# A feed-forward and attention kernel: attention row 0 prepared inside the first feed-forward's chunks, chunk 1's expert weights loaded ahead of the attention weights

## The chip, the cores and the metric

One core of a Trainium2 chip. The metric is the device time of one execution in microseconds (us), median of several runs. The engines are TensorE (PE), VectorE (DVE), ScalarE (ACT), GpSimd (POOL) and SyncE (SP, which only issues DMAs here).

## What is computed

4096 tokens of 128 numbers (16 sequences of 256) go through three residual layers, each on the layer-normed x. The first and the third are the same mixture-of-experts feed-forward (16 experts of width 64, the 4 best within the 2 best of 4 groups, and a shared expert of width 128); the second is a linear attention with 16 heads of 8 and 64 exponential random features. All in float32.

```
y_e = jnp.einsum('enm,emh->enh', silu(x @ w_gate) * (x @ w_up), w_down)
ffn = jnp.einsum('ne,enh->nh', combine, y_e) + (silu(x @ sw_gate) * (x @ sw_up)) @ sw_down
feature(x) = exp(einsum('bhnd,fd->bhnf', x, rf) / sqrt(64) - norm(x))
out = q' @ (k'^T v) / (q' . sum(k') + 1e-6);   attn = out @ w_out^T + b_out
x = x + 0.5 * ffn(layernorm(x)); x = x + attn(layernorm(x)); x = x + 0.5 * ffn(layernorm(x))
```

## The kernel before

X stays in SBUF. Every engine has its own program, written out in order by hand; semaphores with fixed counts are the only links between them. No scheduler moves anything.

**Feed-forward** (`ffn`, 8 chunks of 512 tokens, 9 blocks of 128 hidden units). Block j of a chunk is, on TensorE, the gate product of block j+1 (into pG), the up product of block j (into pU or pC) and the down of block j-3 (added up in pY), each in three matmuls of 128x512 (`three_passes`, L1222 to L1224), since values are split into a high and a low part. ScalarE takes the silu (L649), VectorE multiplies up by silu (L965) and by the token's expert weight cw (L971, gives `gated`), ScalarE copies the high part (`hi_part`), GpSimd makes the low part (`lo_part`, L479), and the down follows. So a chunk's last three downs come in the next chunk. Beside this run the next chunks' normalisation, transposes and routing. In block 3 ScalarE copies pY to y_sb, in block 4 TensorE transposes it into bank T0, in block 5 VectorE adds it to X. Chunk 0, the last three for VectorE and the last two for the others are written out; those between are a loop.

The expert weights of a chunk (cwt) go to DRAM and come back spread over the partitions as cw, by SP: `spread_weights(f)`, one write (L375) and eight loads of 256 KB (L384).

**Attention** (`row`, 16 rows of 256 tokens, written out for rows 0 and 1). A row needs its x normalised and transposed, the query-key-value product of two matmuls (L1407, one each in banks T0 and T1), the q and k values split and stacked with their norms (`qk_hi`, `qk_lo`, `squared_norms`, `norms`, `norm_parts`, `stack_dup`, `v_copy`), four stack transposes (L1414), copies to qk_r, four k units (L1439 twice), the kv product (L1462), four q units and the output. Within row a stand the k and q stack transposes of row a+1 and the product of row a+2.

For row 0 this is done within chunk 7 (`before_attention`: transposes in blocks 2 and 5, the product in block 3, and TensorE waits for both v copies) and after it: the three last downs, then ScalarE's norms with their table load (L676, L700, L702), the stack transposes, y's transposes in bank T2 (which is pY), the add to X, and at the end TensorE waits for all of the feed-forward before `first_k_units(0)`.

## Time and profile before

| | |
|---|---|
| three runs | 547.61, 546.67, 542.84 us, median 546.67 |
| profiled execution | 546.79 us, its span 545.0 us, mean granted clock 0.963 |
| TensorE busy | 498.5 us (91%), 3152 matmuls |
| VectorE / ScalarE / GpSimd busy | 396.6 (73%) / 384.3 (71%) / 279.8 (51%) us |
| DMA | 40.83 MB, mean 75 GB/s |

The span is the stretch that the profiler recorded, 1.8 us shorter than the execution. Busy times are shares of it. PEclk is the clock granted to TensorE as a fraction of 2.4 GHz; it has two levels, 1.2 and 2.4 GHz, and a mean over a stretch lies between 0.5 and 1.

### The profile page before, as it was taken

How to read it: one execution, taken by the hardware profiler on the slowest of the kernel's cores; microseconds unless marked ns; L12 is line 12 of the kernel's file. 1: busy time of each engine (PE TensorE's matmuls, PEld its weight loads, DVE VectorE, ACT ScalarE, POOL GpSimd, SP SyncE). 2: the span in 40 equal slices, each digit the busy share in tenths (PEclk: the TensorE clock that was granted, in tenths of full speed). 3: DMA queues.
4: the chain of work that ended last, by engine and by line, in shares of the span. 5: the costliest groups of instructions: out<-in, count | busy, mean ns of one | idle time of the engine just before them, and what ended most of it. 6: DMA issues, size and time to landing. Idle time of an engine off the chain costs nothing.

```text
span 545.0 us, 11666 instructions
## 1 busy us (share of the span) xinstructions
PE 498.5 (91%) x3152; PEld 380.8 (70%) x3152; DVE 396.6 (73%) x1199; ACT 384.3 (71%) x768; POOL 279.8 (51%) x312
## 2 busy tenths in 40 slices
PE   1697799999999877999999999997999999999996
PEld 0476687787787655776767767675687787787784
DVE  4674788988977553566667676677888988987854
ACT  4474777877865434788888888875877877876553
POOL 3674566766765531122122222363777677676563
PEclk9889799999999886799999999999999999999998
DMA  5273462472473300000000000002475365375371
GB/s 191 53 167 112 108 158 62 94 157 66 91 156 82 76 1 0 1 3 1 0 0 0 0 0 1 2 2 71 90 156 120 77 154 123 74 155 125 76 155 38
DMA packets 25600, 40.83 MB, mean 75 GB/s; under 512 B 3288, under 2 KB 8800, under 8 KB 25568
## 3 DMA queue, kind: packets, MB, share of 16 engines
q1 hardware_dynamic: 25136, 38.69, 30.9%
q10 hardware_dynamic: 432, 1.77, 0.9%
q8 instruction: 13, 0.21, 0.2%
q14 instruction: 19, 0.16, 0.1%
HBM read 37.83 MB, written 2.62 MB: 74 GB/s over the span
## 4 chain that ended last, share of the span: by engine, by line
PE 52%; DVE 3%; ACT 3%; issue 2%; DMA 1%; POOLq 0%; POOL 0%; SPq 0%; ACTq 0%; DVEq 0%
PE T L1414 5%; PE T L1407 4%; PE pU L1462 3%; PE pU L1483 3%; PE pG L1448 3%; PE pG L1222 3%; PE pY L1222 3%; PE pY L1224 3%; PE pY L1223 3%; PE pG L1224 3%; PE pG L1223 3%; PE pU L1222 2%; PE pU L1224 2%; PE pU L1223 2%; PE pC L1495 2%
## 5 line engine op out<-in xcount | busy, mean ns | idle before, releaser
L479 POOL TENSOR_TENSOR gated_lo<-gated,gated_hi 128x512 fp32r<-128x512 f32 x144 | 186.2, 1296 | 99.4 <-ACT gated_hi L559 97.9
L559 ACT ACTIVATE gated_hi<-gated 128x512 fp32r<-128x512 f32 x144 | 90.8, 630 | 76.2 <-DVE gated L971 75.2
L649 ACT ACTIVATE silu_g<-pG 128x512 f32<-128x512 f32 x128 | 75.6, 591 | 2.4 <-PE pG L1224 2.1
L965 DVE TENSOR_TENSOR pU<-pU,silu_g 128x512 f32<-128x512 f32 x80 | 56.0, 700 | 25.5 <-PE pU L1224 23.5
L1222 PE MATMUL pG<-x_hi,w_hi 128*128 (+1 forms) x144 | 66.1, 459 | 4.2 <-ACT silu_s L643 2.6
L1222 PE MATMUL pY<-gated_hi,w_hi 128*128 128x512 f32 x144 | 58.0, 403 | 9.5 <-ACT y_sb L559 5.4
L971 DVE TENSOR_TENSOR gated<-pU,cw 128x512 f32<-128x512 f32 x80 | 55.3, 692 | 14.8 <-DMA cw<-combine_rows 7.5
L1224 PE MATMUL pG<-x_hi,w_lo 128*128 (+1 forms) x144 | 58.1, 404 | 0.0
L1223 PE MATMUL pG<-x_lo,w_hi 128*128 (+1 forms) x144 | 58.0, 402 | 0.0
L1224 PE MATMUL pY<-gated_hi,w_lo 128*128 128x512 f32 x144 | 57.2, 397 | 0.0
L1223 PE MATMUL pY<-gated_lo,w_hi 128*128 128x512 f32 x144 | 56.9, 395 | 0.0
L722 ACT ACTIVATE silu_g<-pG 128x512 f32<-128x512 f32 x64 | 38.5, 603 | 10.0 <-PE pG L1448 9.2
L522 POOL TENSOR_TENSOR X<-X,bout_rows 128x256 f32 (+1 forms) x16 | 11.7, 732 | 64.2 <-DVE X L1123 64.2
L1222 PEld LDWEIGHTS pY<-gated_hi,w_hi 128*128 128x128 f32 x144 | 27.5, 191 | 18.3 <-ACT y_sb L559 5.8
L1222 PEld LDWEIGHTS pG<-x_hi,w_hi 128*128 128x128 f32 x144 | 28.1, 195 | 15.9 <-issue 5.8
L1222 PE MATMUL pU<-x_hi,w_hi 128*128 (+1 forms) x96 | 38.7, 403 | 0.0
L1223 PE MATMUL pU<-x_lo,w_hi 128*128 (+1 forms) x96 | 38.4, 400 | 0.0
L715 ACT ACTIVATE exp_k<-pG 128x512 f32<-128x512 f32 x64 | 35.1, 608 | 4.3 <-PE pG L1439 4.2
L965 DVE TENSOR_TENSOR pC<-pC,silu_g 128x512 f32<-128x512 f32 x48 | 33.4, 696 | 6.3 <-PE pC L1224 6.1
L1224 PE MATMUL pU<-x_hi,w_lo 128*128 (+1 forms) x96 | 37.9, 395 | 0.0
L515 POOL TENSOR_SCALAR stack<-stack 128x512 fp32r<-128x512 f32 x16 | 9.9, 621 | 52.0 <-ACT stack L559 40.5
L1414 PE MATMUL T<-ident_r,stack 128*104 128x128 f32 x256 | 32.0, 271 | 2.8 <-DVE stack L1096 2.0
(145 smaller groups left out, 1143.3 us busy)
## 6 DMA issues: line engine op xcount, KB each, us to landing
cw<-combine_rows SPq DMA_DIRECT2D x128, 256.0 KB, 5.5
X<-x_dram SPq DMA_DIRECT2D x8, 256.0 KB, 2.8
out_dram<-X SPq DMA_DIRECT2D x8, 256.0 KB, 2.1
exp_k<-wall_dram ACTq DMA_DIRECT2D x1, 576.0 KB, 5.1
silu_g<-wall_dram ACTq DMA_DIRECT2D x1, 576.0 KB, 6.5
gated<-wall_dram ACTq DMA_DIRECT2D x1, 576.0 KB, 7.8
combine_rows<-cwt SPq DMA_DIRECT2D x16, 32.0 KB, 1.8
wqkv_sb<-wqkv_dram SPq DMA_DIRECT2D x1, 192.0 KB, 2.7
```

The source lines that it names most:

```text
L479: nc.gpsimd.tensor_tensor(gated_lo[:, j % 3], gated[:, j % 3], gated_hi[:, j % 3].bitcast(F32), ALU.subtract).then_inc(gated_lo_done, 1)
L559: return nc.scalar.activation(o, i, ACT.Copy)
L649: nc.scalar.activation(silu_g[:, (j - 1) % 4], pG[:, j % 2], ACT.Silu).then_inc(silu_done, 1)
L715: nc.scalar.activation(exp_k[:, cols], pG[:, u % 2], ACT.Exp, scale=NF ** -0.5).then_inc(exp_done, 1)
L722: nc.scalar.activation(exp_q[:, u * CT:(u + 1) * CT], pG[:, u % 2], ACT.Exp, scale=NF ** -0.5).then_inc(exp_done, 1)
L965: tt(up, up, silu_g[:, (j - 1) % 4], ALU.mult).then_inc(s_used, 1)
L971: tt(gated[:, j % 3], up, factor, ALU.mult).then_inc(gated_done, 1)
L1222: nc.tensor.matmul(o, w_h, x_h, start=start, stop=False)
L1223: nc.tensor.matmul(o, w_h, x_l, start=False, stop=False)
L1224: return nc.tensor.matmul(o, w_l, x_h, start=False, stop=stop)
L1407: nc.tensor.matmul(bank[:, 0:3 * H], x_t[:, t * P:(t + 1) * P], wqkv_sb[:], start=True, stop=True).then_inc(qkv_ready, 1)
L1414: last = nc.tensor.matmul(bank[0:STACK, i * BT + t * P:i * BT + (t + 1) * P], stack[:, 2 * QG * t + 2 * s + i, :], ident_r[:], start=True, ...
```

## The change

`before_attention` goes; `at(f0, c, j, chunk, block)` names places in the first feed-forward, and the preparation of row 0 is spread over chunks 5 (the first statistics), 6 and 7 in smaller pieces, all through bank T1 but one stack transpose. The two normalisations go from VectorE to GpSimd. The norms are made in chunk 7's block 2. The stack transposes stand in chunk 7's blocks 4, 6 and 8. The first k units come right behind the last block, and the three last downs stand between them, row 1's product and row 0's k units; y's transposes and the add to X stand within row 0. Row 1's product comes between the first two of these downs. On SP `spread_weights(1)` stands ahead of `load_attention`. The helpers `hi_part`, `y_copy`, `add_y`, `down` and `transpose_y` are only moved out of `ffn`. The diff, cut to its core (in the `@@` lines the first line number is that of the profile):

```diff
@@ -296,9 +296,12 @@
 
             return 0 if f0 == 0 else CHUNKS - 2
 
-        def before_attention(c, f0):
-
-            return f0 == 0 and isinstance(c, int) and c == CHUNKS - 1
+        def at(f0, c, j, chunk, block):
...
 
-        def qkv_bank(t):
-            return (T0, T1)[t]
+        def qkv_bank(a, t):
+            return T1 if first_row(a) else (T0, T1)[t]
+
+        def stack_bank(a, s):
+            return T1 if first_row(a) and s == 2 else (T0, T1)[s % 2]
@@ -392,8 +398,9 @@
             load_x(range(1, 4))
             spread_weights(0)
             load_x(range(4, CHUNKS))
+            spread_weights(1)
             load_attention()
-            for f in range(1, CHUNKS + 1):
+            for f in range(2, CHUNKS + 1):
                 spread_weights(f)
@@ -493,13 +500,15 @@
-                        if before_attention(c, f0):
-                            if j == 1:
-                                rstd_of(LN_ATT, 2)
-                            if j == 3:
-                                rstd_of(LN_ATT + 1, 2)
-                            if j == 6:
-                                stack_dup(0)
+                        if at(f0, c, j, CHUNKS - 2, 0):
+                            rstd_of(LN_ATT, 2)
+                            ln_apply(LN_ATT, 0, 2)
+                        if at(f0, c, j, CHUNKS - 2, 3):
+                            rstd_of(LN_ATT + 1, 2)
+                        if at(f0, c, j, CHUNKS - 2, 4):
+                            ln_apply(LN_ATT + 1, BT, 2)
+                        if at(f0, c, j, CHUNKS - 1, 0):
+                            stack_dup(0)
@@ -623,19 +632,22 @@
-                            if j == 2:
-                                act.wait_ge(rf_loaded, 16 * 13)
-                                copy(rf_r[:], rf_raw[:]).then_inc(rf_ready, 1)
-                                copy(ident_r[:], ident[:]).then_inc(ident_r_ready, 1)
-                            if j == 3:
-                                x_t_copy(0, T1)
-                            if j == 4:
-                                qk_hi(0, 0)
-                            if j == 5:
-                                qk_hi(0, 1)
-                            if j == 6:
-                                x_t_copy(1, T1)
+                        if at(f0, c, j, CHUNKS - 2, 2):
+                            act.wait_ge(rf_loaded, 16 * 13)
+                            copy(rf_r[:], rf_raw[:]).then_inc(rf_ready, 1)
+                            copy(ident_r[:], ident[:]).then_inc(ident_r_ready, 1)
+                        if at(f0, c, j, CHUNKS - 2, 3):
+                            x_t_copy(0, T1)
+                        if at(f0, c, j, CHUNKS - 2, 5):
+                            qk_hi(0, 0)
+                        if at(f0, c, j, CHUNKS - 2, 8):
+                            qk_hi(0, 1)
+                        if at(f0, c, j, CHUNKS - 1, 2):
+                            x_t_copy(1, T1)
+                        if at(f0, c, j, CHUNKS - 1, 6):
+                            stack_copy(0, 2)
+                        if at(f0, c, j, CHUNKS - 1, 8):
+                            stack_copy(0, 0)
                         act.wait_ge(g_ready, n0 + (j + 1))
                         if j == 0:
 
@@ -647,6 +659,10 @@
+                        if at(f0, c, j, CHUNKS - 1, 2):
+
+                            nc.scalar.preload_act_table_set("natural_log_exp_and_others")
+                            norms(0)
@@ -670,12 +686,12 @@
+                if f0 == 0:
+
+                    nc.scalar.preload_act_table_set("natural_log_exp_and_others")
                 hi_part((f0 + CHUNKS) * BLOCKS - 1, BLOCKS - 1)
-                if f0 == 0:
-
-                    nc.scalar.preload_act_table_set("natural_log_exp_and_others")
-                    norms(0)
-                y_copy(f0 + CHUNKS - 1)
+                if f0 > 0:
@@ -757,6 +773,8 @@
+                if first_row(a):
+                    y_copy(CHUNKS - 1)
@@ -1011,32 +1026,32 @@
...
+                        if at(f0, c, j, CHUNKS - 3, 8):
+                            att_stats(0)
+                        if at(f0, c, j, CHUNKS - 2, 2):
+                            att_stats(1)
+                        if at(f0, c, j, CHUNKS - 2, 4):
+
+                            dve.wait_ge(const_step, ALL_CONSTS)
+                            dve.wait_ge(rf_ready, 1)
+                            tt(rf_r[64:96, :], rf_raw[64:96, :], rf_r[64:96, :].bitcast(F32),
+                               ALU.subtract).then_inc(rf_ready, 1)
+                        if at(f0, c, j, CHUNKS - 2, 5):
+                            qk_lo(0, 0)
+                            v_copy(0, 0, 0)
+                        if at(f0, c, j, CHUNKS - 2, 8):
+                            qk_lo(0, 1)
+                            v_copy(0, 1, 0)
+                        if at(f0, c, j, CHUNKS - 1, 0):
+                            squared_norms(0)
+                        if at(f0, c, j, CHUNKS - 1, 1):
+                            att_stats(2)
+                        if at(f0, c, j, CHUNKS - 1, 3):
+                            norm_parts(0)
+                        if at(f0, c, j, CHUNKS - 1, 7):
+                            stack_copy(0, 3)
+                        if at(f0, c, j, CHUNKS - 1, 8):
+                            stack_copy(0, 1)
@@ -1044,7 +1059,8 @@
-                add_y(f0 + CHUNKS - 1, CHUNKS - 1, T2 if f0 == 0 else T0)
+                if f0 > 0:
+                    add_y(f0 + CHUNKS - 1, CHUNKS - 1)
@@ -1148,6 +1164,8 @@
+                if first_row(a):
+                    add_y(CHUNKS - 1, CHUNKS - 1, T2)
@@ -1169,6 +1187,9 @@
+                if first_row(a):
+
+                    dve.wait_ge(ffn_x_done, CHUNKS)
@@ -1193,13 +1214,6 @@
-            stack_copy(0, 3)
-            stack_copy(0, 1)
-
-            dve.wait_ge(ffn_x_done, CHUNKS)
-
             attention(dve, row)
             row(ROWS - 2, 0)
@@ -1344,23 +1358,40 @@
...
+                        if at(f0, c, j, CHUNKS - 2, 1):
+
+                            pe.wait_ge(sfc_ready, CHUNKS)
+                            transpose_x(LN_ATT, T1, 2)
+                        if at(f0, c, j, CHUNKS - 2, 3):
+
+                            pe.wait_ge(small_loaded, 16 * 4)
+                            pe.wait_ge(xta_ready, 1)
+                            qkv_tile(0, 0)
+                        if at(f0, c, j, CHUNKS - 2, 6):
+
+                            pe.wait_ge(v_ready, 1)
+                            qkv_tile(0, 1)
+                        if at(f0, c, j, CHUNKS - 1, 0):
+
+                            pe.wait_ge(v_ready, 2)
+                            transpose_x(LN_ATT + 1, T1, 2)
+                        if at(f0, c, j, CHUNKS - 1, 4):
+
+                            pe.wait_ge(xta_ready, 2)
+                            pe.wait_ge(ident_r_ready, 1)
+                            k_stack_parts(0)
+                            transpose_stack(0, 2)
+                        if at(f0, c, j, CHUNKS - 1, 6):
+
+                            pe.wait_ge(qk_even_ready, 1)
+                            transpose_stack(0, 3)
+
+                            pe.wait_ge(ffn_x_done, CHUNKS - 1)
+                            transpose_stack(0, 0)
+                        if at(f0, c, j, CHUNKS - 1, 8):
+
+                            pe.wait_ge(qk_odd_ready, 1)
+                            transpose_stack(0, 1)
@@ -1382,54 +1413,62 @@
-                for j in range(BLOCKS - 3, BLOCKS):
-                    down((f0 + CHUNKS - 1) * BLOCKS + j, j)
-
-                pe.wait_ge(silu_done, (f0 + CHUNKS) * BLOCKS + SILU_CREDIT)
                 if f0 == 0:
 
-                    pe.wait_ge(xta_ready, 2)
-                    pe.wait_ge(ident_r_ready, 1)
-                    transpose_k_stack(0)
-
-                    transpose_y(CHUNKS - 1, T2)
-                    transpose_q_stack(0)
+                    pe.wait_ge(silu_done, CHUNKS * BLOCKS + SILU_CREDIT)
+                    pe.wait_ge(rf_ready, 2)
+                    first_k_units(0)
+                    last_down(BLOCKS - 3)
                     qkv_product(1)
+                    last_down(BLOCKS - 2)
                 else:
+                    for j in range(BLOCKS - 3, BLOCKS):
+                        down((f0 + CHUNKS - 1) * BLOCKS + j, j)
+
+                    pe.wait_ge(silu_done, (f0 + CHUNKS) * BLOCKS + SILU_CREDIT)
                     transpose_y(f0 + CHUNKS - 1)
...
+            def qkv_tile(a, t):
+                nc.tensor.matmul(qkv_bank(a, t)[:, 0:3 * H], x_t[:, t * P:(t + 1) * P], wqkv_sb[:], start=True,
+                                 stop=True).then_inc(qkv_ready, 1)
@@ -1527,6 +1566,10 @@
+                if first_row(a):
+                    last_down(BLOCKS - 1)
+
+                    pe.wait_ge(gated_done, CHUNKS * BLOCKS + Q_CREDIT)
@@ -1542,6 +1585,10 @@
+                if first_row(a):
+                    transpose_y(CHUNKS - 1, T2)
+
+                    pe.wait_ge(ffn_x_done, CHUNKS)
@@ -1576,16 +1623,6 @@
-
-
-            pe.wait_ge(silu_done, CHUNKS * BLOCKS + SILU_CREDIT)
-            pe.wait_ge(gated_done, CHUNKS * BLOCKS + Q_CREDIT)
-            pe.wait_ge(sfc_ready, CHUNKS)
-            pe.wait_ge(ffn_x_done, CHUNKS)
-            pe.wait_ge(y_done, CHUNKS + Y_CREDIT)
-
```

TensorE's order behind chunk 7, before. T0 and T1 are banks; pY is also T2. The rows begin with the last down.

```order
L1222 MATMUL pY<-gated_hi,w_hi 128x512
L1223 MATMUL pY<-gated_lo,w_hi 128x512
L1224 MATMUL pY<-gated_hi,w_lo 128x512
L1414 MATMUL T0<-ident_r,stack 104x128 x4
L1414 MATMUL T1<-ident_r,stack 104x128 x4
L1263 MATMUL pY<-ident,y_sb 128x128 x4
L1414 MATMUL T0<-ident_r,stack 104x128 x4
L1414 MATMUL T1<-ident_r,stack 104x128 x4
L1407 MATMUL T0<-wqkv_sb,x_t 128x384
L1407 MATMUL T1<-wqkv_sb,x_t 128x384
L1439 MATMUL pG<-rf_r,qk_r 128x256 x8
L1462 MATMUL pU<-exp_k,v_ones 32x128 x8
```

And now, from the last stack transpose of row 0 (in block 8 of chunk 7):

```order
L1450 MATMUL T1<-ident_r,stack 104x128 x4
L1478 MATMUL pG<-rf_r,qk_r 128x256 x4
L1236 MATMUL pY<-gated_hi,w_hi 128x512
L1237 MATMUL pY<-gated_lo,w_hi 128x512
L1238 MATMUL pY<-gated_hi,w_lo 128x512
L1435 MATMUL T0<-wqkv_sb,x_t 128x384
L1435 MATMUL T1<-wqkv_sb,x_t 128x384
L1236 MATMUL pY<-gated_hi,w_hi 128x512
L1237 MATMUL pY<-gated_lo,w_hi 128x512
L1238 MATMUL pY<-gated_hi,w_lo 128x512
L1478 MATMUL pG<-rf_r,qk_r 128x256 x4
```

The stack transposes and the y transposes are gone from between the downs and the k units, and the downs stand among the k units (the third follows directly).

ScalarE's order in chunk 7, blocks 2 and 3, now. Before, the one table load and the two norm instructions stood behind the chunk's last high part, and no load in the chunk.

```order
L568 ACTIVATE x_t<-T1 128x256
L661 ACTIVATE silu_g<-pG 128x512
L664 ACT_TABLE_LOAD
L716 ACTIVATE ln_n2<-n2,norm2_least 128x64
L718 ACTIVATE norm<-ln_n2 128x64
L568 ACTIVATE gated_hi<-gated 128x512
L568 ACTIVATE y_sb<-pY 128x512
L661 ACT_TABLE_LOAD
L661 ACTIVATE silu_g<-pG 128x512
```

The norms moved up by more than six blocks, and silu's table is loaded again behind them; a third load stands behind chunk 7.

SP's queue after the last four X loads, now:

```order
L361 DMA X<-x_dram 128x2x256 x4
L381 DMA combine_rows<-cwt 64x128
L390 DMA cw<-combine_rows 64x2x512 x8
L364 DMA wqkv_sb<-wqkv_dram 128x384
L365 DMA wout_sb<-wout_dram 128x128
L366 DMA bout_rows<-b_out_dram 128x128
L371 DMA rf_raw<-rft_dram 8x64 x12
L372 DMA rf_raw<-norm_sel_dram 8x256
```

The write and the eight loads of chunk 1's weights moved ahead of the sixteen attention loads.

## Rows read from the trace of the kernel before

**Rows 1.** Windows: start:end, length, busy (x instructions) PE, PEld, DVE, ACT, POOL, clock, DMA share, GB/s
```profile
172.93:206.40 33.47, 27.04 (x100) 20.22 (x99) 18.01 (x43) 14.95 (x31) 16.49 (x16) 0.87 0.28 62
206.40:213.03 6.63, 5.88 (x26) 4.72 (x24) 1.98 (x3) 1.79 (x3) 0.00 (x0) 0.50 0.00 0
213.03:227.07 14.04, 11.69 (x79) 8.88 (x77) 5.21 (x17) 9.22 (x22) 1.59 (x3) 0.70 0.01 1
227.07:236.76 9.69, 9.49 (x99) 6.92 (x99) 6.45 (x21) 8.23 (x20) 2.29 (x4) 1.00 0.01 2
...
152.52:172.93 20.41, 19.32 (x89) 15.67 (x87) 16.76 (x46) 10.98 (x21) 11.57 (x10) 1.00 0.49 107
```

**Rows 2.** Timeline of TensorE, chunk 7: start, length, engine, line, operation; idle before it
```profile
174.97 0.39 PE L1222 MATMUL pG<-x_hi,w_hi 128*128 128x512 f32 x1
...
177.01 0.39 PE L1222 MATMUL pG<-x_hi,w_hi 128*128 128x512 f32 x1
...
181.50 1.45 PE L1407 MATMUL T<-wqkv_sb,x_t 128*128 128x384 f32 x4
182.50 0.69 PE L1222 MATMUL pG<-x_hi,w_hi 128*128 128x512 f32 x1
```

**Rows 3.** Timeline of TensorE, chunk 1, blocks 3 to 5
```profile
57.25 0.80 PE L1222 MATMUL pY<-gated_hi,w_hi 128*128 128x512 f32 x1 [5.36 <-ACT y_sb L559]
...
61.81 0.60 PE L1263 MATMUL T<-ident,y_sb 128*128 128x128 f32 x4
62.16 0.48 PE L1222 MATMUL pG<-x_hi,w_hi 128*128 x1
```

**Rows 4.** Timeline of VectorE, chunk 1, block 1
```profile
55.35 0.69 DVE L971 TENSOR_TENSOR gated<-pU,cw 128x512 f32<-128x512 f32 x1 [7.27 <-DMA cw<-combine_rows]
```

**Rows 5.** Timeline of SP's queue, 42 to 51 us
```profile
42.19 0.37 SPq L355 DMA_DIRECT2D X<-x_dram  x1
42.60 0.47 SPq L358 DMA_DIRECT2D wqkv_sb<-wqkv_dram  x1
...
48.54 0.60 SPq L375 DMA_DIRECT2D combine_rows<-cwt  x1
50.45 5.13 SPq L384 DMA_DIRECT2D cw<-combine_rows  x8
```

**Rows 6.** Timeline of TensorE, the waits in chunk 6 and in chunk 7's block 4
```profile
168.66 0.30 PE L1249 MATMUL T<-ident,combine 128*128 128x128 f32 x1 [1.09 <-DVE combine L939]
...
186.98 0.94 PE L1263 MATMUL T<-ident,y_sb 128*128 128x128 f32 x4 [1.94 <-DVE v_ones L1078]
```

**Rows 7.** GpSimd: its timeline at two places, and all normalisations (min/median/max ns)
```profile
152.16 2.67 POOL L479 TENSOR_TENSOR gated_lo<-gated,gated_hi 128x512 fp32r<-128x512 f32 x2 [0.55 <-ACT gated_hi L559]
...
177.68 0.71 POOL L418 TENSOR_TENSOR rstd<-vareps,minus_half 128x2 f32<-128x2 f32 x1
...
L471 POOL TENSOR_SCALAR xn<-X,meanvar,rstd x12: 791/797/848, 15.3 to 363.0; 128x128 f32<-128x128 f32 x12
```

**Rows 8.** Timeline of TensorE in the attention rows at full clock
```profile
340.14 0.84 PE L1439 MATMUL pG<-rf_r,qk_r 104*128 104x256 f32 x4
341.06 1.53 PE L1407 MATMUL T<-wqkv_sb,x_t 128*128 128x384 f32 x4
342.52 1.07 PE L1483 MATMUL pU<-silu_g,kv_own 128*32 128x256 f32 x16
...
344.31 0.66 PE L1495 MATMUL pC<-ident,o_sb 128*128 128x128 f32 x4
...
348.28 0.61 PE L1508 MATMUL pC<-wout_sb,on_t 128*128 128x128 f32 x4
...
348.97 0.87 PE L1414 MATMUL T<-ident_r,stack 128*104 128x128 f32 x8
```

**Rows 9.** Timeline of ScalarE behind chunk 7: the table load and what follows
```profile
203.58 1.28 ACT L676 ACT_TABLE_LOAD   x1
204.88 0.35 ACT L700 ACTIVATE ln_n<-n,norm_least 128x64 f32<-128x64 f32 x1
```

126 lines of the change are left out of this document (45 added, 81 removed).

## The prediction

> **What bounds the kernel now.** I read the page first: TensorE is busy 91% of the span, so the question is where its remaining time goes and where its clock is low. The clock line of the page has two low places, near 20 to 60 us and near 180 to 230 us. The windows [rows 1] measure the second: from the start of the last chunk (chunk 7) to the end of its downs 33.47 us at a mean clock of 0.87, then 6.63 us at 0.50, then attention row 0 in 14.04 us at 0.70, where row 1 takes 9.69 us at 1.00. A low value is a mix of the two levels, 1.2 and 2.4 GHz. Everything else up to the end is already close to TensorE's own work. So I cost both edits in TensorE's time, following its order and asking at each wait when the other engine delivers.
>
> The unit is one block of a feed-forward chunk at full clock: nine matmuls, 2.04 us from one gate product to the next [rows 2]. Two query-key-value matmuls cost 1.00 us in the chunk [rows 2].
>
> **Edit 1: chunk 1's weights ahead of the attention loads.** In chunk 1 block 3's down began at 57.25 after 5.36 us of idle, so TensorE was there at 51.9; the y transposes behind block 4 came at 61.81 and block 5 at 62.16 [rows 3]. The 4.56 us between the down and those transposes hold 2.72 us of work at full clock (a down of 0.68 and a block), so the slow clock after the stall cost another 1.8. The cause is one step further back: VectorE waited 7.27 us for the expert weights cw, which came at 55.35 [rows 4]. They were late because SP's queue issued the last X load at 42.19, then from 42.60 sixteen small attention loads, and only at 48.54 the write of the combine weights and at 50.45 the first of the eight cw loads [rows 5]. After the change the write stands at 42.60, 5.94 us earlier. The last X load (256 KB) is still in flight then, which before was over, so I take 5.2 to 5.9 us: cw at 49.4 to 50.2. Block 3's down started 1.9 us behind VectorE's product [rows 3, 4] (ScalarE's two copies lie between), so it is ready at 51.3 to 52.1, and TensorE hardly waits. Without the stall, block 5 starts at 51.9 + 0.68 (the down) + 2.04 + 0.35 = 55.0 instead of 62.16: 7.2 us. But VectorE is then 1.3 to 2.1 us behind, and has almost no idle time until it delivers chunk 2's combine weights at block 5; TensorE gives back 0.4 to 1.1 us there. Net gain 6.1 to 6.8 us; I take **6.4**. The sixteen attention loads now start behind the cw loads, near 50, over 100 us before their first use. If they had been needed earlier, they would have been the next thing late.
>
> **Edit 2: row 0 prepared in chunks 5 to 7, last downs in row 0.** All times here are on the old clock, without edit 1.
>
> Chunk 6 took 20.41 us with one wait of 1.09 us for the combine weights [rows 1, 6]. It now gets two transposes (0.2), and both query-key-value matmuls (1.0), which leave chunk 7, so that part moves and costs nothing in sum. New waits: (a) the transposes at block 1 need GpSimd's xn. GpSimd does its last low parts until 154.8, then the reciprocal root (0.71 and a step ahead of it, about 1.0 us) and now two normalisations of 128x128 at 0.80 us each [rows 7], where VectorE had done them. That is 157.6; TensorE is there two blocks (4.1 us) after the start of chunk 6 and a little, near 156.7, so it waits 0.9 us. (b) At block 6 TensorE needs the first v copy, and behind it stand the combine transpose and block 7. VectorE is busy 16.76 of chunk 6's 20.41 us [rows 1] and gets 2.5 us more (two statistics, rf's low part, two pairs of stack and v copies). Before, it delivered the combine weights 1.1 us too late; now they move with TensorE's 1.6 us of delay (0.2 + 0.9 + 0.5), 1.3 us of the new work stands ahead of them, and v's copy is 0.6 us of the rest: near 170.0, with TensorE there at 168.9. I take 1.15 us, in place of the old 1.09. Chunk 7 then starts at 174.7 instead of 172.93. Queued behind ScalarE's moved stack copies are the silus, which run a block ahead and so absorb 0.55 us.
>
> Chunk 7: eight blocks and two thirds, 17.8 us, transposes of xn and y 0.2 + 0.35, and four stack transposes of four matmuls, 0.35 to 0.44 each from 0.70 us for eight [rows 8]: 1.8. The old wait for v (1.94 us before 186.98 [rows 6]) and the ones like it have their sources a block or more earlier now. New is ScalarE's switch in block 2: load the ln/exp table, Ln, Exp, and load silu's again. A load takes 1.28 us and Ln starts at its end (203.58 to 204.88) [rows 9]. So silu of block 3 ends at 183.5 instead of about 181.7, and TensorE's gate product of block 5 is ready for it at 183.1: 0.45 us. Two more loads are thus nearly covered; uncovered they cost 2.56.
>
> The Trainium skill has a rule that speaks against this: "ScalarE: Activation LUTs", section "What ACT_TABLE_LOAD costs", puts a switch at about 2.66 us, load and drain together. The trace agrees with the load's part alone; by the page's figure silu would come 2.8 us later, an estimate, and the kernel would take about 528.3 us.
>
> So chunk 7 with its stack transposes ends at 174.7 + 20.6 = 195.3, where before the downs ended at 206.4 and the k transposes had not begun [rows 1].
>
> Row 0: a full row takes 9.69 us; it lacks the previous row's o product, o transposes and projection (matmul groups of 1.07, 0.66 and 0.61 us [rows 8] that overlap a little, so with one small pair about 2.1) and adds its own first k units (0.92) and the product for row 1 (1.46) [rows 8], three downs (2.04) and y's transposes (0.35): 12.4 us. Waits: the k transposes of row 1 need the norms of row 1 (ScalarE's Ln and Exp behind VectorE's squares), 0.45 us instead of the old 2 us; and TensorE now waits at the next xn transposes, because y's transposes, VectorE's add to X and its normalisation all go through bank T2 in series (0.7 + 0.6 us): 1.35. Row 1 starts at 195.3 + 14.2 = 209.5; it started at 227.07 [rows 1]. That is 17.6 us at full clock throughout.
>
> The clock: behind 1.94 us of idle the four y transposes took 0.94 us [rows 6] where they take 0.60 at full clock [rows 3]; chunk 6, with its 1.09 us, shows 1.00 throughout [rows 1]. My waits are 0.9 to 1.35 us, with 0.45 and 1.35 close together in row 0. A slow stretch costs 1.8 (above). I take one, and 0.8 us for a wait that this working misses. Edit 2: 17.6 - 2.6 = **15**.
>
> **Sum.** The profiled execution took 546.79 us, 0.12 above the median of the three runs. 546.8 - 6.4 - 15 = 525.4; predicted **525.5**.
>
> **Rivals.**
> - As worked out, 0.60: 525.5, own range 521.5 to 529.5.
> - No slow stretch and no missed wait, 0.15: 546.8 - 6.8 - 17.6 = 522.4. For it: no wait reaches 1.7 us. Against: short waits stand close together in row 0.
> - New waits take part of the gain, 0.17: chunk 6's VectorE, GpSimd's normalisations or ScalarE's switch run late enough for two waits of 1.9 us, each with its slow stretch, 2 x 3.7 = 7.4 us: 532.8. For it: VectorE has some 1 us of slack left in chunk 6.
> - The loads are not what held cw back, or the last X load holds the write as long, 0.04: edit 1 gives nothing, 531.9. Against: SP waited for nothing between 42.60 and 48.54, where the write stood next [rows 5].
> - Slower, 0.04: the frequent short waits keep TensorE at 1.2 GHz from chunk 6 on, as in the 6.63 us at 0.50 [rows 1], where no wait was long. The work from 174.7 to row 1 is about 32 us, and at half clock it takes 64: 546.8 - 6.4 - 17.6 + 32 = 554.8. It decides once more than three quarters of that stretch (24 us of work) is slow.
>
> **How the numbers follow.** A measurement of this kernel can hardly tell less than 1% (5.5 us) from no change. All but the last rival are below 541.3, with little of the third spilling over: faster 0.93, same 0.04, slower 0.03. The range goes from 520 (the second case, and the lowest of the runs before was 3.8 us under the median) to 533, which takes in the third and fourth.
>
> **What the changed profile would show.** Edit 1: no idle above 1 us in chunk 1, full clock there, VectorE's wait for cw under 2 us; and an idle before the combine transpose under 1.2 us. Edit 2: waits of about 0.9 us for xn and 1.2 us for v in chunk 6, two table loads in chunk 7 with at most 0.5 us of idle before the gate product of block 5, no idle above 1 us in the rest of chunk 7, and the first k units directly behind its last block. In row 0 an idle of 1.3 us before the xn transposes. From chunk 6's start to row 1's o product about 57 to 60 us, where it was 74.55 [rows 1]. I am wrong if a clock of 0.5 stretches over more than one window of 4 us there, or if TensorE idles over 2 us at one of these places.

## The result and the profile after

The changed kernel takes 525.22 us (median of 4 runs, 523.57 to 527.23), the kernel before 545.83 us in the same session (4 runs, 542.84 to 547.61). The ratio is 0.9617, 95% interval 0.9579 to 0.9656: 3.8% faster. 525.5 was predicted. The profiled execution took 527.23 us, 2.0 above its median, with a span of 525.4 (before 545.0), so the stretches below are compared with each other, not with the medians.

The profile's page after, the engines' busy times and the granted clock in 40 slices:

```profile
PE 489.3 (93%) x3152; PEld 372.9 (71%) x3152; DVE 397.5 (76%) x1195; ACT 386.1 (73%) x770; POOL 282.7 (54%) x316
...
PEclk9989999999998999999999999999999999999999
```

TensorE is busy 93% of the span, up from 91%. The clock line has two slices of 8 left, the third and the thirteenth; before, its lowest slices were 7 and 6. The windows of the stretches of [rows 1], first chunk 1, then chunk 6, chunk 7, row 0 and row 1 (start:end, length, busy PE, PEld, DVE, ACT, POOL, clock, DMA share, GB/s):

```profile
44.47:63.00 18.53, 18.53 (x93) 14.88 (x92) 14.96 (x52) 14.97 (x28) 12.94 (x14) 1.00 0.61 137
146.19:172.36 26.17, 22.80 (x95) 17.55 (x94) 21.10 (x57) 12.85 (x28) 16.49 (x18) 0.93 0.41 95
172.36:193.66 21.30, 20.59 (x102) 16.41 (x100) 14.71 (x28) 15.02 (x27) 12.25 (x11) 1.00 0.39 84
193.66:207.69 14.03, 11.93 (x96) 8.63 (x95) 7.31 (x20) 10.80 (x25) 3.81 (x5) 1.00 0.00 1
207.69:217.38 9.69, 9.50 (x99) 6.92 (x99) 6.45 (x21) 8.05 (x20) 2.30 (x4) 1.00 0.01 2
```

From the start of chunk 6 to row 1's o product it is 61.50 us, where it was 74.55 [rows 1]: 13.05 less. In chunk 1 TensorE is busy without a gap at full clock; before, it was busy 13.98 of the 19.34 us from 43.66 to 63.00, at 0.82. Row 1, which nothing touched, takes the same 9.69 us.

**Where the 19.6 us of the span went.** Executions of either kernel differ in when the first expert chunk gets going. A mark that all of them have is TensorE's first wait for silu_s, and behind it come the transposes of the combine weights. TensorE's timeline, first of the kernel before (the mark, then the transpose that chunk 1 makes of chunk 2's combine weights and the one that chunk 5 makes of chunk 6's):

```profile
24.15 0.80 PE L1222 MATMUL pG<-x_hi,w_hi 128*128 128x512 f32 x1 [2.16 <-ACT silu_s L643]
...
66.95 0.27 PE L1249 MATMUL T<-ident,combine 128*128 128x128 f32 x1
...
148.22 0.27 PE L1249 MATMUL T<-ident,combine 128*128 128x128 f32 x1
```

and of the kernel after:

```profile
25.10 0.50 PE L1236 MATMUL pG<-x_hi,w_hi 128*128 128x512 f32 x1 [2.16 <-ACT silu_s L655]
...
60.42 0.27 PE L1263 MATMUL T<-ident,combine 128*128 128x128 f32 x1
...
141.88 0.27 PE L1263 MATMUL T<-ident,combine 128*128 128x128 f32 x1
```

| stretch | before | after | difference |
| --- | --- | --- | --- |
| start to the mark | 24.15 | 25.10 | +0.95 |
| mark to chunk 1's transpose of the combine weights (edit 1) | 42.80 | 35.32 | -7.48 |
| to chunk 5's transpose of them | 81.27 | 81.46 | +0.19 |
| to row 1's o product (edit 2) | 78.85 | 65.81 | -13.04 |
| row 1 to the end | 317.93 | 317.71 | -0.22 |
| span | 545.0 | 525.4 | -19.6 |

**Edit 1 in the rows.** SP's queue, and VectorE's first product with cw (the row that answers to [rows 4]), then VectorE's combine weights for chunk 2:

```profile
42.50 0.37 SPq L361 DMA_DIRECT2D X<-x_dram  x1
42.91 0.49 SPq L381 DMA_DIRECT2D combine_rows<-cwt  x1
45.28 5.13 SPq L390 DMA_DIRECT2D cw<-combine_rows  x8
```

```profile
50.08 0.69 DVE L986 TENSOR_TENSOR gated<-pU,cw 128x512 f32<-128x512 f32 x1 [1.22 <-DMA cw<-combine_rows]
...
59.73 0.27 DVE L954 SCALAR_TENSOR_TENSOR combine<-kept,w_sum 128x64 f32<-128x64 f32 x1
```

The write stands directly behind the last X load, and cw is there 7.17 us later; before it took 6.81 [rows 4, 5]. So the X load still in flight cost 0.36 us at most. VectorE waits 1.22 us in place of 7.27, TensorE not at all. Combine is begun at 59.73 and TensorE transposes it at 60.42 without a wait: VectorE had made up what it was behind.

**Edit 2 in the rows.** TensorE's waits above 0.5 us between the start of chunk 6 and row 1. These are all of them:

```profile
151.46 0.41 PE L1244 MATMUL T<-ident,xn 128*128 128x128 f32 x2 [0.91 <-POOL xn L478]
...
165.75 1.58 PE L1435 MATMUL T<-wqkv_sb,x_t 128*128 128x384 f32 x2 [2.46 <-DVE v_ones L1094]
...
181.51 0.50 PE L1236 MATMUL pG<-x_hi,w_hi 128*128 128x512 f32 x1 [0.56 <-ACT silu_g L661]
...
199.29 0.92 PE L1450 MATMUL T<-ident_r,stack 128*104 128x128 f32 x8 [0.52 <-DVE stack L1112]
...
203.28 0.41 PE L1244 MATMUL pY<-ident,xn 128*128 128x128 f32 x2 [1.39 <-DVE xn L847]
```

Five waits, at the five places that were named: 0.91 (0.9 predicted), 2.46 (1.15), 0.56 (0.45), 0.52 (0.45) and 1.39 (1.35). One of them is twice its predicted size, and behind it alone the clock falls. The query-key-value product at 165.75 (one of the two, in two records) takes 1.58 us, and the windows at that place read:

```profile
164.00:168.00 4.00, 2.25 (x5) 1.45 (x6) 2.99 (x5) 0.65 (x3) 1.07 (x1) 0.73 0.01 2
168.00:172.00 4.00, 4.00 (x16) 3.22 (x16) 2.05 (x4) 2.11 (x6) 1.29 (x1) 0.84 0.25 73
```

Why v comes late is in VectorE's and GpSimd's timelines of chunk 6, VectorE first:

```profile
151.31 1.34 DVE L893 TENSOR_TENSOR g_wins<-g_sum 128x64 f32<-128x64 f32 x1
152.58 1.33 DVE L894 TENSOR_TENSOR g_eq<-g_sum 128x64 f32<-128x64 f32 x1
...
163.84 1.37 DVE L954 SCALAR_TENSOR_TENSOR combine<-kept,w_sum 128x64 f32<-128x64 f32 x1
...
165.41 0.28 DVE L1094 COPY v_ones<-T 128x128 f32<-128x128 f32 x1
```

```profile
151.28 2.55 POOL L486 TENSOR_TENSOR gated_lo<-gated,gated_hi 128x512 fp32r<-128x512 f32 x2
...
163.81 1.26 POOL L486 TENSOR_TENSOR gated_lo<-gated,gated_hi 128x512 fp32r<-128x512 f32 x1 [0.86 <-ACT gated_hi L568]
```

The same combine takes 0.27 us at 59.73. Here it starts 0.03 us behind a low part of GpSimd's and ends 0.14 us behind its end; the comparisons at 151.31 and 152.58 (0.22 us each where no low part runs) do the same with two low parts. Such a collision is no rarity. In each of the chunks 2 to 5 the second comparison is held in the same way, here in chunk 2, VectorE's row and GpSimd's:

```profile
70.18 1.32 DVE L894 TENSOR_TENSOR g_eq<-g_sum 128x64 f32<-128x64 f32 x1
```

```profile
68.85 2.56 POOL L486 TENSOR_TENSOR gated_lo<-gated,gated_hi 128x512 fp32r<-128x512 f32 x2
```

It takes 1.32 us at 90.56, 110.92 and 131.26 too, and TensorE waits nowhere from 57 to 150 us for more than 0.4 us. The kernel before has the same collisions in its chunks 2 to 5 (1.32 or 1.33 us, at 76.55, 96.90, 117.26 and 137.61), and in its chunk 6 the combine weights were the row held, beside a low part that ran from 167.12:

```profile
167.13 1.38 DVE L939 SCALAR_TENSOR_TENSOR combine<-kept,w_sum 128x64 f32<-128x64 f32 x1
```

The 1.1 us by which this row exceeds 0.27 is the size of the wait of 1.09 us of [rows 6]. So it was this collision, not VectorE's amount of work, that made TensorE wait there; e9 below shows it for the changed kernel. The Trainium skill, "SBUF — State Buffer", section "SBUF: two separate sides", describes such a thing: VectorE and GpSimd share a pair of ports as "an exclusive lock, not a bandwidth split", for one when a VectorE operation has two inputs in SBUF and GpSimd's reads SBUF. The rows of the changed kernel agree with it: both inputs of each are in SBUF and GpSimd's low parts read SBUF, while the products with an input in PSUM keep their 0.69 to 0.70 us beside GpSimd's low parts.

### The profile page after: what moved, and what is told of

It reads as the page before. It is cut to its first block, busy times and chain, and to the rows that moved or that the text cites. A ratio compares the mean times of both kernels' runs of the same rounds, so it can differ in the third digit from the quotient of the medians.

```text
span 525.4 us, 11666 instructions
## 1 busy us (share of the span) xinstructions
PE 489.3 (93%) x3152; PEld 372.9 (71%) x3152; DVE 397.5 (76%) x1195; ACT 386.1 (73%) x770; POOL 282.7 (54%) x316
## 4 chain that ended last, share of the span: by engine, by line
PE 77%; DVE 8%; issue 5%; ACT 5%; POOL 2%; DMA 2%; POOLq 0%; SPq 0%; DVEq 0%; ACTq 0%
PE pG L1236 6%; PE pG L1237 5%; PE pG L1238 5%; PE pY L1236 5%; PE pY L1238 5%; PE pY L1237 5%; PE T L1450 5%; PE T L1435 4%; PE pU L1236 3%; PE pU L1237 3%; PE pU L1238 3%; PE pU L1501 3%; PE pU L1522 3%; PE pG L1487 3%; PE pC L1534 2%
## 5 line engine op out<-in xcount | busy, mean ns | idle before, releaser
L1236 PEld LDWEIGHTS pG<-x_hi,w_hi 128*128 128x128 f32 x144 | 27.7, 192 | 17.5 <-issue 6.6
L986 DVE TENSOR_TENSOR gated<-pC,cw 128x512 f32<-128x512 f32 x48 | 33.2, 692 | 1.6
```

The source lines that it names most:

```text
L986: tt(gated[:, j % 3], up, factor, ALU.mult).then_inc(gated_done, 1)
L1236: nc.tensor.matmul(o, w_h, x_h, start=start, stop=False)
```

## The experiments

The theory, A: each edit gives what its stretch shows, independently of the other; what is left in chunks 6 to row 0 is waits of known source, the largest of them lengthened by VectorE's collisions with GpSimd. Rivals: the edits help each other (or take from each other); v is late because VectorE has too much work, in whatever order; the table switch or the placing of the downs matters more than the waits beside them show. Each kernel is the changed one with the edit shown, unless it says otherwise. All ratios are to the kernel before on the same chip, whose medians were 545.2, 546.05 and 545.85 us.

| kernel | median us (lowest to highest, runs) | ratio, 95% interval |
| --- | --- | --- |
| e1_weights_only | 539.02 (537.81 to 540.71, 4) | 0.9879 (0.9829 to 0.9929) |
| e2_row0_only | 535.03 (534.57 to 535.79, 4) | 0.9802 (0.9758 to 0.9845) |
| e3_norm_on_vector | 527.25 (527.00 to 527.43, 4) | 0.9663 (0.9621 to 0.9706) |
| e4_compare_later | 526.36 (524.80 to 527.66, 4) | 0.9654 (0.9609 to 0.9698) |
| e5_product_later | 526.05 (524.77 to 527.32, 2) | 0.9641 (0.9571 to 0.9711) |
| e6_no_table_switch | 524.74 (523.84 to 525.64, 2) | 0.9617 (0.9550 to 0.9684) |
| e7_y_earlier | 525.72 (524.56 to 526.44, 4) | 0.9639 (0.9588 to 0.9690) |
| e8_downs_first | 530.27 (528.19 to 532.35, 2) | 0.9718 (0.9640 to 0.9797) |
| e9_combine_first | 524.68 (524.23 to 524.75, 4) | 0.9616 (0.9575 to 0.9656) |
| e10_all_three | 522.56 (520.96 to 523.11, 6) | 0.9571 (0.9539 to 0.9604) |

An edit worth 1 us is within the spread of these medians. For e3 to e10 the stretches of the profiled executions therefore decide. They run between three rows of TensorE's timeline: chunk 6's xn transposes, chunk 7's xn transposes, chunk 7's last stack transposes, and end at row 1's o product.

| kernel | chunk 6 part | chunk 7 part | row 0 part | wait in chunk 6 for v (or combine) | clock fell behind it |
| --- | --- | --- | --- | --- | --- |
| changed kernel | 22.94 | 18.84 | 14.45 | 2.46 | yes |
| e3_norm_on_vector | 22.24 | 18.84 | 14.43 | 1.84 | yes |
| e4_compare_later | 21.23 | 18.82 | 14.44 | 2.36 | no |
| e5_product_later | 22.42 | 18.86 | 14.45 | 2.07 (combine) | yes |
| e6_no_table_switch | 21.26 | 17.81 | 14.44 | 2.45 | no |
| e7_y_earlier | 21.30 | 18.80 | 13.49 | 2.46 | no |
| e8_downs_first | 22.94 | 18.86 | 20.33 | 2.47 | yes |
| e9_combine_first | 20.18 | 18.83 | 14.43 | 1.36 | no |
| e10_all_three | 19.66 | 18.82 | 13.50 | 0.84 (combine) | no |

**e1_weights_only: edit 1 alone, on the kernel before.**

```diff
             load_x(range(4, CHUNKS))
+            spread_weights(1)
             load_attention()
-            for f in range(1, CHUNKS + 1):
+            for f in range(2, CHUNKS + 1):
                 spread_weights(f)
```

> The kernel before, with chunk 1's weights ahead of the attention loads and nothing else. In the changed kernel chunk 6 began 6.33 us earlier (146.19 against 152.52), although chunk 0 ended 0.8 us later. If that is edit 1's share and the two edits are independent: 6.3 us less than before, about 539.5 us, and the stretch from chunk 6 to row 1 stays at 74.5 us with its windows at a clock of 0.5 to 0.9. Rival: part of the 6.3 us is luck of the profiled run (port or DMA timing in chunk 0), then 4 to 5 us less. Rival: the clock at chunk 7 depends on what came before, then the stretch from chunk 6 on changes by 2 us or more too.

539.02 us. From the mark (25.46) to chunk 1's transpose of the combine weights (61.51) its profile takes 36.05 us, 6.75 less than before. The waits of chunks 6 and 7 are 1.10, 1.94 and 1.44 us (before 1.09, 1.94 and 1.89). The stretch from chunk 5's transpose of the combine weights to row 1, which this edit does not touch, takes 76.35 us where it took 78.85.

**e2_row0_only: edit 2 alone, as the changed kernel with the attention loads ahead again.**

```diff
             load_x(range(4, CHUNKS))
-            spread_weights(1)
             load_attention()
-            for f in range(2, CHUNKS + 1):
+            for f in range(1, CHUNKS + 1):
                 spread_weights(f)
```

> The changed kernel with the attention loads ahead of chunk 1's weights again, as before. Edit 2 alone. The trace gave 13.05 us from chunk 6's start to row 1's o product (61.50 against 74.55). So 545.8 - 13.1 = 532.7 us, chunk 1 with its wait of 7.3 us of VectorE for the weights and 5.4 us of TensorE, and the wait for v in chunk 6 about 2.4 us again. If the two edits help each other, it is over 534; if the sum of both alone exceeds the pair, under 531.

535.03 us. TensorE's timeline in chunk 1, the stall and what comes behind it:

```profile
58.22 0.80 PE L1235 MATMUL pY<-gated_hi,w_hi 128*128 128x512 f32 x1 [5.38 <-ACT y_sb L567]
...
69.14 0.30 PE L1262 MATMUL T<-ident,combine 128*128 128x128 f32 x1 [0.53 <-DVE combine L953]
```

By the medians e1 gives 6.2 us and e2 10.2 (against 545.2), together 16.4, and the two edits at once 20.0 on the same base. That looks like edits that help each other by 3.6 us. The stretches say otherwise. From chunk 5's transpose of the combine weights (150.52) to row 1's o product (216.21) e2 takes 65.69 us, the changed kernel 65.81: with edit 2 in, edit 1 changes nothing there.

What differs is what follows the stall. From the stalled down to chunk 2's transpose e2 takes 10.92 us, the kernel before 9.70 (57.25 to 66.95). Of the 1.2 us, 0.53 is the wait shown above: in e2 the combine weights met a low part of GpSimd's (1.39 us at 67.60, the low part from 67.58), in the kernel before they didn't (0.27 us). The rest is the clock, which stays low for longer behind e2's stall: 0.50 in the 3.8 us behind it and 0.87 from 62.00 to 66.00, where the kernel before has 0.51 in the 3.8 us behind its stall and 1.00 from 61.00 to 65.00, in the same code.

So edit 1 is worth 7.5 us by the execution of before and 8.6 by e2's. The price of edit 2 is less certain than 13.2 and 13.0 us (78.85 less 65.69 and 65.81) make it seem, since both rest on one execution of the old stretch, which e1 ran in 76.35. Against that it is 10.5 us. The profile of before is one with much low clock: its mean is 0.963, where the seven executions of that kernel beside e1 and e2 lie between 0.963 and 0.978. The rival of e1's expectation, that the stretch changes with what came before it, has its sign met (2.5 us), and one profile of each can't tell it from the spread between executions. A stall's price here has a part of fixed length, the idle, and a slow stretch behind it that varies by 0.7 to some 2 us. Within that, and the start's 1.3 us, the parts add up; a mutual help or loss of 1 or 2 us is not excluded.

**e3_norm_on_vector: row 0's first normalisation on VectorE, as before the change.**

```diff
                         if at(f0, c, j, CHUNKS - 2, 0):
                             rstd_of(LN_ATT, 2)
-                            ln_apply(LN_ATT, 0, 2)
...
+                        if at(f0, c, j, CHUNKS - 2, 0):
+                            ln_apply(LN_ATT, 0, 2)
```

(The first place is GpSimd's program, the second VectorE's.)

> The changed kernel with row 0's first normalisation on VectorE, at the end of chunk 6's block 0, where GpSimd had it. In the changed kernel VectorE's two comparisons of the routing took 1.34 and 1.33 us (0.22 in other chunks) while GpSimd did low parts at 151.28 to 153.83, which its normalisation (1.59 us) had pushed there, and the wait for v and the combine weights grew to 2.46 us with a slow stretch behind. Theory A, shared access to SBUF (the Trainium skill, SBUF - State Buffer, section SBUF: two separate sides, says that GpSimd and a VectorE instruction with two SBUF inputs exclude each other): without the pushed low parts the comparisons take 0.22 each, the wait for xn (0.91) goes, the v wait falls to 0.5 to 1.3 us and the clock stays at 1.00: 0.9 + 1.3 + 1.8 = 4 us less, about 521.2. Theory B, VectorE simply has too much work in chunk 6: it gets 0.6 us more, the v wait stays at 2.4 us or grows, only the 0.91 goes: 524.5 to 525.5.

527.25 us: nothing gained, against theory A's figure. VectorE's timeline, the two normalisations:

```profile
150.19 1.56 DVE L846 TENSOR_SCALAR xn<-X,meanvar,rstd 128x128 f32<-128x128 f32 x2 [0.43 <-POOL rstd L425]
```

They take 1.56 us, 0.60 elsewhere. A low part of GpSimd's ran from 150.13 for 1.28 us, and they end 0.34 us behind it, which is about the time of the second one. The collision was moved, not removed: the comparisons are back at 0.22 us, the wait for xn is 0.81 in place of 0.91, and the combine weights still take 1.37 (163.61, beside a low part from 163.59). The wait for v is 1.84.

**e4_compare_later: in chunk 6 the comparisons behind block 2's product.**

```diff
-                            if j == 1:
+                            if j == (2 if at(f0, c, 0, CHUNKS - 2, 0) else 1):
                                 route_compare(f + 1, steps)
                                 route_equal(f + 1, steps)
```

> The changed kernel with chunk 6's two routing comparisons and the multiplication behind them one block later on VectorE (behind block 2's product, when GpSimd is idle, 153.8 to 156.2). No work is added or taken away. Theory A (GpSimd and VectorE exclude each other): the comparisons take 0.22 us each instead of 1.34 and 1.33, VectorE is up to 2.2 us ahead at the v copy unless another pair of instructions collides, the wait for v falls from 2.46 to about 1.2 us or less, below what slowed the clock: 2.5 to 3.5 us less, 521.7 to 522.7. Theory B (the work alone, or a slow fetch of instructions there): the durations or the wait stay, 525.2.

526.36 us, where theory A had 521.7 to 522.7. VectorE's timeline:

```profile
152.61 0.70 DVE L980 TENSOR_TENSOR pC<-pC,silu_g 128x512 f32<-128x512 f32 x1 [1.97 <-PE pC L1238]
...
153.95 0.22 DVE L893 TENSOR_TENSOR g_wins<-g_sum 128x64 f32<-128x64 f32 x1
154.08 0.22 DVE L894 TENSOR_TENSOR g_eq<-g_sum 128x64 f32<-128x64 f32 x1
...
163.00 1.37 DVE L954 SCALAR_TENSOR_TENSOR combine<-kept,w_sum 128x64 f32<-128x64 f32 x1
```

The comparisons no longer collide, and yet v's wait is 2.36 us. Now VectorE idles 1.97 us ahead of block 2's product: the 2.2 us of collision had lain where it would have waited for TensorE anyway. A collision costs only what the idle behind it doesn't hold. The one of the combine weights has no idle behind it and is still there.

**e5_product_later: the second query-key-value product one block later.**

```diff
-                        if at(f0, c, j, CHUNKS - 2, 6):
+                        if at(f0, c, j, CHUNKS - 2, 7):
 
                             pe.wait_ge(v_ready, 1)
                             qkv_tile(0, 1)
```

(and ScalarE's qk_hi(0, 1) behind block 8's silu in place of ahead of it)

> The changed kernel with the second query-key-value matmul, and its wait for v, behind block 7 of chunk 6 instead of block 6, and ScalarE's two copies of it behind the silu of block 8. The combine transpose at block 6 no longer stands behind the wait for v. Theory A: v was only 0.4 us behind the combine weights on VectorE (165.21 against 165.69), so the wait keeps its length but for 0.4 us and changes its name to the combine weights, 2.0 to 2.1 us, the slow stretch stays: 524.5 to 525.5. Theory B, the moved product is what holds TensorE: the wait goes to about 1 us, 521 to 522.

526.05 us. The wait moves to the next thing that VectorE delivers late:

```profile
165.72 0.30 PE L1263 MATMUL T<-ident,combine 128*128 128x128 f32 x1 [2.07 <-DVE combine L954]
```

It is 0.39 us shorter than v's was, since the two copies behind combine no longer count; the chunk 6 part is 22.42 with the clock down, against 22.94.

**e6_no_table_switch: row 0's norms copied in place of Ln and Exp, so this kernel leaves out part of the computation, and with it the two table loads in chunk 7.**

```diff
-                            nc.scalar.preload_act_table_set("natural_log_exp_and_others")
-                            norms(0)
+                            norms(0, copy_only=True)
```

> The changed kernel with row 0's norms copied instead of passed through Ln and Exp, so that part of the computation is left out, and ScalarE switches no table within chunk 7: two loads of 1.28 us go. My account: they cost only the 0.56 us of idle ahead of block 5's gate product and nothing else, 524.6 us. Rival, by the page's figure of the Trainium skill (ScalarE: Activation LUTs, What ACT_TABLE_LOAD costs: 2.66 us a switch, load and drain): if a drain hides in the trace, up to 2.7 us less, 522.5.

524.74 us. The chunk 7 part is 17.81 us in place of 18.84: the whole switch, with what Ln and Exp take beyond two copies, costs 1.03 us. Nearly all of it lies at the one wait, which the timeline gives as 0.56 us. From chunk 7's xn transposes on, the two kernels' TensorE rows agree to 0.01 us up to this gate product, 6.39 us behind them (172.03) here:

```profile
178.42 0.39 PE L1239 MATMUL pG<-x_hi,w_hi 128*128 128x512 f32 x1
```

In the changed kernel it starts 7.11 us behind them (181.51 less 174.40), 0.72 later, and the matmul behind it 0.83 later. Matmuls of this size take 0.39 us each, but start 0.23 apart, one over the other; a wait also takes away that overlap, so it costs more than the idle time beside it. At the stack transposes (183.80 and 180.47) the difference is 0.96 us. Around the switch ScalarE's timeline in the changed kernel reads:

```profile
176.14 1.28 ACT L664 ACT_TABLE_LOAD   x1
177.43 0.35 ACT L716 ACTIVATE ln_n<-n,norm_least 128x64 f32<-128x64 f32 x1
...
179.57 1.28 ACT L661 ACT_TABLE_LOAD   x1
180.86 0.60 ACT L661 ACTIVATE silu_g<-pG 128x512 f32<-128x512 f32 x1
```

Both loads take 1.28 us, and the next activation starts 0.01 us behind them; the activations ahead of them (175.52 and 178.95, 0.60 us each) end 0.02 us before.

**e7_y_earlier: in row 0 the y transposes ahead of the second q unit.**

```diff
+                if first_row(a):
+                    transpose_y(CHUNKS - 1, T2)
                 if has(a, 0):
                     q_unit(a, 1)
                     kv_product(a, 1, p)
                 if first_row(a):
-                    transpose_y(CHUNKS - 1, T2)
-
                     pe.wait_ge(ffn_x_done, CHUNKS)
```

> The changed kernel with y's transposes in row 0 ahead of the q unit 1 and the second half of the kv product instead of behind them, the wait for the add to X stays where it is. The chain transposes, add (0.6), normalisation (0.6) is 1.39 us of idle of TensorE at present; 0.9 us of other matmuls now lie over it: the idle falls to about 0.5 us, 0.9 us less, 524.3. If the add or the normalisation is held by something else (row 2's root from GpSimd, VectorE's stack copy), nothing changes: 525.2. The copy of y by ScalarE ended at 200.1, q unit 0 at 200.35, so a new wait of more than 0.3 us ahead of the transposes is not expected.

525.72 us by the median, no measurable difference from 525.22. Its profile shows the gain where it was sought, on TensorE in row 0:

```profile
200.45 0.41 PE L1244 MATMUL pY<-ident,xn 128*128 128x128 f32 x2 [0.58 <-DVE xn L847]
```

0.58 us in place of 1.39, and the row 0 part 13.49 in place of 14.45. It also shows something else. Up to there this kernel is the changed kernel, instruction for instruction, and has the same wait for v:

```profile
165.53 0.91 PE L1435 MATMUL T<-wqkv_sb,x_t 128*128 128x384 f32 x2 [2.46 <-DVE v_ones L1094]
```

The product takes 0.91 us, not 1.58: the clock stayed at 1.00, and the chunk 6 part is 1.64 us shorter. After the same 2.46 us of idle the clock fell in one execution and held in another.

**e8_downs_first: the three last downs ahead of row 0's first k units.**

```diff
+                    last_down(BLOCKS - 3)
+                    last_down(BLOCKS - 2)
+                    last_down(BLOCKS - 1)
                     first_k_units(0)
-                    last_down(BLOCKS - 3)
                     qkv_product(1)
-                    last_down(BLOCKS - 2)
```

(and the one inside the row taken out)

> The changed kernel with the three last downs together ahead of the first k units and row 1's product, as they stood before the change, all else the same. They wait for GpSimd's low parts (ready at 194.61 and 196.55), 0.3 and 1.3 us, and push row 1's product back by 2.9 us, and with it the norms for the k transposes of row 1. Expected 2.5 to 3.5 us more, 528.2, and another 1.8 if the clock falls. Rival: TensorE has other work to put over the waits, at most 1.3 us more, 526.5: then the interleaved downs were worth little, and the gain of edit 2 was that the stacks were ready.

530.27 us. TensorE in row 0:

```profile
195.67 0.50 PE L1236 MATMUL pY<-gated_hi,w_hi 128*128 128x512 f32 x1 [0.96 <-POOL gated_lo L486]
...
201.12 0.92 PE L1451 MATMUL T<-ident_r,stack 128*104 128x128 f32 x8 [1.67 <-DVE stack L1112]
```

and its window from 202.00 to the o product (from 192.90 to 202.00 the clock is 1.00):

```profile
202.00:212.65 10.65, 9.27 (x49) 6.64 (x49) 4.08 (x11) 5.31 (x12) 0.00 (x0) 0.52 0.01 2
```

The downs had been cover for two waits. Without it TensorE waits 0.96 us for the last low part and 1.67 for the norms in place of 0.52, 2.1 us together. Behind these, in the profiled execution, the clock stays near its lower level to the end of the row. The row 0 part grows by 5.88 us; less the 2.1 of idle that leaves some 3.8 for the clock. That is the dearer of only two executions, 532.35 us at a mean clock of 0.983. The other took 528.19 us at 0.997, and can't have held this slow stretch: by an estimate from the window above, 10.65 us at 0.52 would alone bring the mean over 526 us down to 0.990. So scattering the three downs is worth about 3 us by the execution without the slow stretch (528.19 against 525.22), and more than their own 2.0 us of work in the one with it.

**e9_combine_first: in chunk 6 the combine weights ahead of the add of y.**

```diff
-                        if j == 5 and prev:
+                        y_last = at(f0, c, j, CHUNKS - 2, 5)
+                        if j == 5 and prev and not y_last:
                             add_y(f - 1, c - 1)
...
                                 route_kept(f + 1, steps)
                                 route_weights(f + 1, steps)
+                        if y_last:
+                            add_y(f - 1, c - 1)
```

> The changed kernel, but in chunk 6's block 5 VectorE writes kept and the combine weights ahead of its add of y to X, not behind it. In the changed kernel combine began at 163.84, beside GpSimd's low part of 163.81, and took 1.37 us where it takes 0.27 elsewhere. Now it begins near 163.2, about 0.6 us before that low part. Theory A (the 1.1 us by which v's wait of 2.46 exceeded the predicted 1.15 are this collision): combine takes 0.27 us, the wait of TensorE for v falls to 1.2 to 1.5 us, no slow stretch follows, and chunk 6 from its xn transposes to chunk 7's, 22.94 us, falls to 20.0 to 20.4. The clock alone is worth 1.7 of that, since the same stretch took 21.3 us in the kernels where the wait was 2.4 and the clock stayed full. Theory B (v is late for VectorE's amount of work, whatever its order): the wait stays at 2.3 to 2.5 us and the stretch at 21.2 to 22.9. By A the median is 0.9 to 2.9 us below the changed kernel's 525.2, by B the same; the spread of 1.3 us with the start of the kernel can hide that, so the stretch decides.

524.68 us. VectorE, then TensorE:

```profile
162.96 0.27 DVE L954 SCALAR_TENSOR_TENSOR combine<-kept,w_sum 128x64 f32<-128x64 f32 x1
163.11 0.68 DVE L961 SCALAR_TENSOR_TENSOR X<-T,X 128x512 f32<-128x512 f32 x1
```

```profile
164.38 0.91 PE L1438 MATMUL T<-wqkv_sb,x_t 128*128 128x384 f32 x2 [1.36 <-DVE v_ones L1097]
```

Combine is over when GpSimd's low part begins at 163.54, and takes 0.27 us. The add of y, with one input in PSUM, lies beside that low part and takes its usual 0.68. The wait for v is 1.36 us, 1.10 less, exactly what combine had lost (1.37 less 0.27). The chunk 6 part is 20.18 us. Against the executions in which the clock held (21.23 to 21.30) that is 1.1 us, against the changed kernel's profile 2.8. So theory A stands for this part: 1.10 of the 2.46 us was the collision, and the amount of work, which is the same here, falls as the cause of the difference. The other 1.36 us is not the collision's.

**e10_all_three: the edits of e5, e7 and e9 together.**

> The changed kernel with three edits together: the combine weights ahead of the add of y in chunk 6's block 5 (as in e9_combine_first), the second query-key-value product of row 0 at block 7 in place of 6 (as in e5_product_later), and in row 0 the y transposes ahead of q unit 1 (as in e7_y_earlier). Theory A: in e5 the wait for v had only moved to the combine transpose (2.07 us), since combine was the late one; with combine written by 163.6 TensorE waits under 0.5 us there and under 0.5 us for v at block 7, so chunk 6's stretch from its xn transposes to chunk 7's is 19.0 to 19.6 us where the changed kernel has 22.94, and row 0 from its last stack transpose to row 1's o product is 13.5 where it has 14.45. Together 4.3 to 4.9 us: median 520.3 to 521.5. Theory B (VectorE's amount of work holds the chunk, not its order): one wait near 2 us remains at one of the two places, the stretch stays above 20.8 us, and the median is 523 to 525.

522.56 us (520.96 to 523.11): all six runs are below the changed kernel's lowest, 523.57. Ratio 0.9571. TensorE's rows:

```profile
163.80 0.33 PE L1266 MATMUL T<-ident,combine 128*128 128x128 f32 x1 [0.84 <-DVE X L961]
...
198.73 0.41 PE L1247 MATMUL pY<-ident,xn 128*128 128x128 f32 x2 [0.57 <-DVE xn L847]
```

Combine itself is no longer late, but its transpose goes into the bank from which VectorE must first have added y, so 0.84 us remain where under 0.5 was expected. The stretch from chunk 6's xn transposes to row 1's o product is 51.98 us, 4.25 less than in the changed kernel's profile, just under the expected 4.3 to 4.9, though 1.7 of that is a slow stretch that the changed kernel doesn't have in every execution. The median is 2.7 us lower, not the expected 3.7 to 4.9: the expectation took its price from a profile 2.0 us above its median. This version is the fastest of all, 2.7 us below the changed kernel.

## Why the prediction held, and where it did not

The total came out 0.3 us off, but two terms of the sum missed on opposite sides, and part of the closeness is luck. The sum started from a profiled execution, 546.79 us; the profiled execution of the changed kernel is 527.23, so like against like the change took 19.6 us where 21.3 was predicted. The 0.3 comes of a median that lies 2.0 us below its profile.

**Edit 1 (6.4 predicted).** The order of the queue, the arrival of cw (49.4 to 50.2 predicted, 50.08 measured), full clock in chunk 1 and VectorE's wait under 2 us are as worked out. The gross 7.2 us is near the measured 7.5. What failed is "TensorE gives back 0.4 to 1.1 us there", at the transpose for chunk 2: there is no wait, in e1 neither (61.51). VectorE was 1.22 us late, and idles less than 0.2 us at a time for the next four blocks, working through its share ahead of TensorE; by block 5 it is 0.4 us early. The gain is 6.75 us in e1, 7.5 to 8.6 in the changed kernel against before and e2.

**Edit 2 (15 predicted, 13.0 measured against the profile before, 10.5 against e1's).** Chunk 6 took 26.17 us where 22.2 was predicted, with the slow stretch priced apart at 1.8; chunk 7 with its stack transposes 21.30 (20.6); row 0 14.03 (14.2). Of the 4.0 us in chunk 6 one part is that slow stretch, 1.7 us by the chunk 6 parts of the same code with it and without. It was foreseen in the sum, but placed nowhere. Another 0.4 us is a slip of adding: the terms named for chunk 6 (0.2, 1.0, 0.9 and 1.15 in place of 1.09) lead from 172.93 to 175.1, not to 174.7. The rest is mainly the wait for v, 2.46 us in place of 1.15, and here a step failed: "v's copy is 0.6 us of the rest: near 170.0". From the start of chunk 6 that is 17.5 us; measured it is 19.5 (the copy ends at 165.69, the chunk starts at 146.19). The old end of the combine weights (168.5, so 16.0 from the start of the chunk) plus all that was named, 1.6 of TensorE's delay, 1.3 of new work and 0.6 for the copies, is 19.5. I had let some 2 us of it vanish in VectorE's idle time of the chunk, 20.41 less 16.76 us [rows 1]. But in the changed kernel that idle stands at the chunk's head, where e4 shows 1.97 us of it ahead of block 2's product, and from there to v VectorE never idles more than 0.16 us at a time. VectorE's timeline in chunk 6 of the kernel before could have told:

```profile
154.25 0.69 DVE L971 TENSOR_TENSOR gated<-pU,silu_s 128x512 f32<-128x512 f32 x1 [1.23 <-PE pU L1224]
...
156.31 0.70 DVE L965 TENSOR_TENSOR pU<-pU,silu_g 128x512 f32<-128x512 f32 x1 [0.76 <-PE pU L1224]
```

Its idle time stands at the chunk's head there as well, and from the second row to the combine weights it never idles over 0.16 us at a time. Idle time counts where it stands, ahead of or behind the new work.

TensorE was there 0.7 us later than worked out (17.10 from the start of the chunk, where 16.4 was predicted; 0.3 of this is again the prediction's adding, since 168.66 less 1.09 and the 1.6 of delay make 169.2, not 168.9), which is why the wait exceeds its prediction by 1.3 and not by 2.0.

**The collision.** I read the old wait of 1.09 us as VectorE's amount of work. It was the combine weights held for 1.38 us by GpSimd's low part, in the kernel before as in the changed one. That does not explain the miss, as the collision was in the base of the sum, but it is what could be taken away, and e9 did.

**The table switch.** The Trainium skill, "ScalarE: Activation LUTs", section "What ACT_TABLE_LOAD costs", puts a switch at about 2.66 us. The estimate by that figure (a silu 2.8 us later, 528.3 us) did not come true: silu's activation starts 0.01 us behind a load of 1.28, and e6 puts the whole switch at 1.03 us. 0.45 was predicted for its one wait, 0.56 measured; but a wait costs more than its idle time (0.83 us for this one, by e6), and what the switch cost beyond the 0.45 is most of the 0.7 us by which chunk 7 is over its term. Every wait of the sum was priced by its idle time alone.

**Its own signs.** The prediction named signs of being wrong, and one of them showed. TensorE idles over 2 us at one of its places, 2.46 us at v, so by its own test the account of chunk 6 is wrong there. The other did not show: no window of 4 us stands at 0.5 there, the lowest being 0.73. From chunk 6's start to row 1's o product it is 61.50 us, above the 57 to 60 that was expected.

**The rivals.** Two new waits of 1.9 us with two slow stretches (532.8): there was one. Full clock throughout (522.4): the profiled execution has a slow stretch, e4, e6 and e7 have none, with the same wait in front, and their profiled executions took 523.84 to 524.80 us. e6 and e7 differ from the changed kernel only behind that place, so both cases can come up in the same code. How much of the spread of its times (523.57 to 527.23) comes from this is open: its four executions have mean clocks of 0.992, 0.992, 0.992 and 0.996, and the fastest is one of those at 0.992. The slower case, short waits that keep TensorE at 1.2 GHz, did not happen here, but over 10 us, at a clock of 0.52, in one of e8's two executions, where the cover of the three downs was gone.

The unplaced 0.8 us "for a wait that this working misses" and the 1.8 for a slow stretch together made up for part of what chunks 6 and 7 took beyond their terms (4.0 and 0.7 us), and edit 1's surplus of 1.1 us for more. The total was closer than its parts.

## What to carry to other kernels

Move a stall's cause, here an order in a DMA queue, and the gain is the idle time plus a slow stretch behind it; the second varied by 0.7 to some 2 us between executions here, so read both in more than one trace, of the kernel before as well. Count for a wait the overlap that it takes from the work around it, not its idle time alone. When work is added to an engine with idle time, ask whether that idle lies behind the addition and ahead of the one who waits; if not, the whole of it arrives. A small VectorE operation that takes five or six times its usual time, and ends with one of GpSimd's, is waiting for it: change places with an operation that reads PSUM, but only where no idle already holds the loss. Most such rows here cost TensorE nothing. Matmuls that nobody waits for were worth most at the places where TensorE would wait.

## What the runs showed of the hardware

- Some VectorE operations that start beside a running 128x512 low part of GpSimd's end within 0.15 us of its end: the comparisons (0.22 to 1.34 us) and the combine weights (0.27 to 1.37), which have both inputs in SBUF. Two normalisations, with one tensor as input, were held by 1 us (0.60 to 1.56). Operations with an input in PSUM don't change (0.68, 0.70).
- GpSimd's normalisations didn't hold the comparisons, though they read SBUF as well: at 15.37 and 15.51, beside normalisations that run from 14.94 to 18.13, the comparisons take 0.22 us each. By the Trainium skill, "SBUF — State Buffer", section "SBUF: two separate sides", a VectorE operation with two inputs in SBUF is held by a GpSimd operation that reads SBUF; these rows differ from it, and they decide here.
- After the same idle of 2.4 us at the same place the granted clock fell to its lower level in three executions (2.42, 2.46, 2.47) and held at 1.00 in three (2.36, 2.45, 2.46). After single waits of 0.9 and 1.4 us it held in all; after 1.84 and 2.07 it fell. After 0.96 and 1.67 us within 6 us of each other in e8 it fell too, and was at 0.52 over the next 10.65 us, with a wait of 1.39 us among them.
- The first wait for silu_s ends between 24.09 and 25.46 us in the twelve profiles, though the kernels are alike up to there. This moves the whole execution by up to 1.4 us, as much as several of the edits tried here.
